# A selective scan between its projections and its output product: who builds the diagonal, how the loads are cut, and where the skip term and the gate are applied

### Which function is being tuned?

```python
x = x + mamba(layernorm(x), ...)     # the block that the change touches
x = x + attention_and_experts(layernorm(x), ...)

# mamba: batch 2, 2048 tokens, 256 features, d_inner 512, 16 states
xz = xn @ in_proj_w.T + in_proj_b
x_in, z = jnp.split(xz, 2, axis=-1)
xc = jax.nn.silu(causal_conv4(x_in, conv_w) + conv_b)
Bmat, Cmat = jnp.split(xc @ x_proj_w.T + x_proj_b, 2, axis=-1)
delta = jnp.clip(jax.nn.softplus(xc @ dt_proj_w.T + dt_proj_b), 0.0001, 10.0)
A = -jnp.exp(A_log)
flags = jnp.arange(L) % 16 == 15

def step(h, inp):
    d_t, B_t, C_t, x_t, flag = inp
    dA = jnp.exp(jnp.clip(d_t[..., None] * A, -10.0, 0.0))
    dBx = d_t[..., None] * B_t[:, None, :] * x_t[..., None]
    h = dA * h + dBx
    hn = jnp.maximum(jnp.linalg.norm(h, axis=-1, keepdims=True), 1e-06)
    scale = jnp.where(hn > 10.0, 10.0 / hn, 1.0)
    h = jnp.where(flag, h * scale, h)
    y_t = jnp.sum(C_t[:, None, :] * h, axis=-1) + D * x_t
    return (h, y_t)

y = scan(step) * jax.nn.silu(z)
out = y @ out_proj_w.T + out_proj_b
mamba = layernorm(residual + out, norm_alpha, norm_bias)
```

### What does the change do?

The diagonal is no longer made by GpSimd in the scan, from `bt` and a mask, but by VectorE in the projections: four operations of 128x816 for each batch row and turn, stored to DRAM and loaded again by the scan beside `ut`. The layouts in DRAM put the two batch rows next to each other, so a load of `ut` takes both at once, and C comes in one load for each half block, of which every partition reads one contiguous 8 KB run. The order of the loads in the queue changes. The skip term joins the eviction of y in the scan (two `scalar_tensor_tensor` in place of one copy), and GpSimd gates y in the last four steps of the block that follows. x and silu(z) are therefore loaded in the scan, at an offset of one token, and no longer behind it. VectorE still clips each whole step in one operation. At the start of the scan VectorE waits for the loads counted by `end_in`, the last ones of the first group.

```diff
                     sp.wait_ge(b_out, i * B + b + 1)
-                    sp.dma_start(scr["ct"][b, :, bass.ds(i * BLK + CH, BLK)], bc[b][NS:2 * NS, :])\
+                    sp.dma_start(scr["ct"][bass.ds(i * (2 * SUB), 2 * SUB), b].rearrange("h n t -> n h t"),
+                                 bc[b][NS:2 * NS, 0:BLK].rearrange("n (h t) -> n h t", t=TB // 2))\
                       .then_inc(bc_stored[b], 16)
-                    sp.wait_ge(b_lo, i * B + b + 1)
-                    for part in range(3):
-                        sp.dma_start(scr["bt"][part, b, bass.ds(i * BLK, BLK), :].rearrange("(a p) n -> p a n", p=P),
-                                     bt[b][:, :, part]).then_inc(bc_stored[b], 16)
                     if b == 0:
                         sp.wait_ge(dl_done, i * M2 + MI)
                         store("dl", dl[0], i, 0, dl_stored[0])
                 store_ut(i, 0)
+                for b in range(B):
+                    sp.wait_ge(dg_done, (i * B + b + 1) * SUB)
+                    for part in range(3):
+                        sp.dma_start(scr["dg"][part, bass.ds(i * BLK, BLK), b, :].rearrange("(a p) n -> p a n", p=P),
+                                     dg[b][:, :, part * NS:(part + 1) * NS, :].rearrange("p a n w -> p a (n w)"))\
+                          .then_inc(bc_stored[b], 16)
...
+            def diagonals(i, b):
+                dve.wait_ge(b_lo, i * B + b + 1)
+                for a in range(SUB):
+                    dve.tensor_tensor(dg[b][:, a], mask[:].unsqueeze(1).broadcast_to([P, 3 * NS, W1]),
+                                      bt[b][:, a].rearrange("p s n -> p (s n)").unsqueeze(2)
+                                      .broadcast_to([P, 3 * NS, W1]), ALU.mult).then_inc(dg_done, 1)
+
             def turn(i, first):
                 inputs(i, 0)
                 if not first:
...
                 products(i, 0, first)
                 steps(i, 1, first)
                 b_rests(i, 1)
+                diagonals(i, 0)
                 u_rests(i, 0, first)
+                diagonals(i, 1)
...
             def load_d(k, q):
-                sp.dma_start(dl[q][:], scr["dl"][:, :, :, bass.ds(k * TB, TB)])\
+                sp.dma_start(dl[q][:], scr["dl"][:, :, :, bass.ds(k * TB + CH, TB)])\
                   .then_inc(in_d[q], 16)
-            def load_b(k, q):
-                for j, (_, part) in enumerate(KCUT):
-                    for b in range(B):
-                        sp.dma_start(bt[q][j * CH:(j + 1) * CH, :, b, :],
-                                     scr["bt"][part, b, bass.ds(k * TB, TB), :].rearrange("(c t) n -> t c n", t=CH))\
-                          .then_inc(in_b[q], 16)
-
             def load_u(k, v):
-                for j, (part, _) in enumerate(KCUT):
-                    for b in range(B):
-                        sp.dma_start(ut[v][j * CH:(j + 1) * CH, :, b, :],
-                                     scr["ut"][part, b, bass.ds(k * TB + v * (TB // 2), TB // 2), :]
-                                     .rearrange("(c t) d -> t c d", t=CH)).then_inc(in_u[v], 16)
+                steps = bass.ds(k * TB + v * (TB // 2), TB // 2)
+                for j, (part, other) in enumerate(KCUT):
+                    for name, tile, cut in (("dg", diag[v], other), ("ut", ut[v], part)):
+                        sp.dma_start(tile[j * CH:(j + 1) * CH].rearrange("t c b d -> t c (b d)"),
+                                     scr[name][cut, steps].rearrange("(c t) b d -> t c (b d)", t=CH)).then_inc(in_u[v], 16)
             def load_c(k, v):
-                for b in range(B):
-                    sp.dma_start(ct[v][:, b], scr["ct"][b, :, bass.ds(k * TB + v * (TB // 2) + CH - 1, TB // 2)]
-                                 .unsqueeze(0).broadcast_to([P, NS, TB // 2])).then_inc(in_c[v], 16)
+                sp.dma_start(ct[v][:].rearrange("p b n t -> p (b n t)"),
+                             scr["ct"][bass.ds(2 * k + v, 1)].rearrange("h b n t -> h (b n t)")
+                             .broadcast_to([P, B * NS * (TB // 2)])).then_inc(in_c[v], 16)
             def store(k, q):
                 sp.dma_start(scr["ys"][:, :, :, bass.ds(k * TB, TB)], ys[q][:])\
                   .then_inc(stored[q], 16)
+            def load_x(k):
+                sp.dma_start(xg[:], scr["xc"][:, :, :, bass.ds(k * TB + CH - 1, TB)]).then_inc(in_x, 16)
+
+            def load_z(k):
+                sp.dma_start(zg[:], scr["zs"][:, :, :, bass.ds(k * TB + CH - 1, TB)]).then_inc(in_z, 16)
+
             def turn(k, u, m, first, last):
+                if not first:
+                    sp.wait_ge(fed, k * NH2)
+                    load_u(k, 1)
+                    sp.wait_ge(c_done, k * NH2)
+                    load_c(k, 1)
+                    if not (isinstance(k, int) and k == 1):
+                        sp.wait_ge(gated, MI * (k - 1))
+                        load_z(k - 1)
+                        store(k - 2, u)
+                    else:
+                        load_z(k - 1)
                 if more(k, 2):
                     sp.wait_ge(exp_done, (k + 1) * NSTR)
                     load_d(k + 2, u)
+                if not first:
+                    sp.wait_ge(y_out, 4 * k)
+                load_x(k)
                 if more(k, 1):
                     sp.wait_ge(fed, k * NH2 + NC_)
                     load_u(k + 1, 0)
                     sp.wait_ge(c_done, k * NH2 + NC_)
                     load_c(k + 1, 0)
-                if not first:
-                    sp.wait_ge(y_out, 4 * k)
-                    store(k - 1, 1 - u)
-                if more(k, 2):
-                    sp.wait_ge(diag_done, (k + 1) * NH2)
-                    load_b(k + 2, u)
-                if more(k, 1):
-                    sp.wait_ge(fed, (k + 1) * NH2)
-                    load_u(k + 1, 1)
-                    sp.wait_ge(c_done, (k + 1) * NH2)
-                    load_c(k + 1, 1)
             sp.dma_start(decay[:], w["a_log"]).then_inc(consts, 16)
-            sp.dma_start(mask[:], w["mask"]).then_inc(consts, 16)
             sp.dma_start(ident[:], w["ident"]).then_inc(consts, 16)
             load_d(0, 0)
-            load_b(0, 0)
             load_u(0, 0)
             load_c(0, 0)
             load_u(0, 1)
             load_c(0, 1)
             load_d(1, 1)
-            load_b(1, 1)
             for b in range(B):
-                sp.dma_start(c_end[:, b], scr["ct"][b, :, L:L + CH].unsqueeze(0).broadcast_to([P, NS, CH]))\
+                sp.dma_start(c_end[:, b], scr["ce"][b].unsqueeze(0).broadcast_to([P, NS, CH]))\
                   .then_inc(end_in, 16)
+            for name, tile in (("xc", x_end), ("zs", z_end)):
+                sp.dma_start(tile[:].rearrange("p m b t -> p (m b) t"),
+                             scr[name][:, :, :, L:L + CH].rearrange("p m b t -> p (m b) t")).then_inc(end_in, 16)
+            sp.dma_start(skip[:], w["skip"]).then_inc(end_in, 16)
...
             def feed(k, u, m, h):
                 v, c, b = h // NC_, h // 2, h % 2
-                s = k * NH2 + h
-                pe.wait_ge(diag_done, s + 1)
                 if h % NC_ == 0:
                     pe.wait_ge(in_u[v], IN_U * (2 * m + u + 1))
                 for d in range(MI):
...
                     cut = [x for x in (BLK, 2 * BLK) if lo < x < hi]
                     for x, y in zip([lo] + cut, cut + [hi]):
                         mm = pe.matmul(inp[b][:, x:y], ut[v][:, c % (NC_ // 2), b, d * P:(d + 1) * P],
-                                       diag[h % 4][:].rearrange("p n w -> p (n w)")[:, x - lo:y - lo],
+                                       diag[v][:, c % (NC_ // 2), b, x - lo:y - lo],
                                        start=True, stop=True)
...
                     dve.wait_ge(stored[u], 16 * m)
+                dve.wait_ge(in_x, 16 * (k + 1))
                 src = py[q][:].rearrange("p (m b t) -> p m b t", m=2, b=B)
-                dve.tensor_copy(ys[u][:, 2 * q:2 * q + 2, :, half * 64:half * 64 + 64],
-                                src[:, :, :, half * 64:half * 64 + 64]).then_inc(y_out, 1)
+                now = slice(half * 64, half * 64 + 64)
+                for d in range(2):
+                    last = dve.scalar_tensor_tensor(ys[u][:, 2 * q + d, :, now], xg[:, 2 * q + d, :, now],
+                                                    skip[:, 2 * q + d:2 * q + d + 1], src[:, d, :, now], ALU.mult, ALU.add)
+                last.then_inc(y_out, 1)
...
             dve.memset(tiny[:], 1e-30).then_inc(cleared, 1)
             dve.sem_inc(head_done, 2)
+            dve.wait_ge(end_in, 16 * (B + 3))
             for q in range(2):
                 dve.memset(ring_v[:, q * NC_:(q + 1) * NC_, :, :, 0], 0.0).then_inc(zero_done, 1)
             dve.wait_ge(a_done, 1)
...
-            def diagonal(k, u, m, h):
-
-                s = k * NH2 + h
-                if h == 0:
-                    pool.wait_ge(in_b[u], IN_B * (m + 1))
-                if not (isinstance(k, int) and k == 0 and h < 4):
```

(111 more changed lines are left out.)

51 lines of the change are left out of this document (24 added, 27 removed).

### Where does the old version spend its time?

One profiled execution on the slowest core, in us unless ns is written; L12 is line 12 of the kernel. 1 busy time (PEld: TensorE's weight loads), 2 busy tenths in 40 slices (PEclk: granted clock), 3 DMA queues, 4 the chain that ended last, 5 costly groups with the idle time before them and its releaser, 6 DMA issues. The chain is left out here.

```text
span 3484.7 us, 50911 instructions
## 1 busy us (share of the span) xinstructions
PE 2553.6 (73%) x14867; PEld 1517.7 (44%) x14955; DVE 2246.1 (64%) x3649; ACT 1620.4 (47%) x3281; POOL 1364.5 (39%) x1064
## 2 busy tenths in 40 slices
PE   6888347777777777435753999899899997438994
PEld 3333136776676677333320333333333332435662
DVE  6555289999999997264444777677677772431222
ACT  3333557666767661122210566566566666301220
POOL 0111168888888885552550121221221222240003
PEclk9999669999999999767875999999999998758997
DMA  3333345454545442721333010110110100341013
GB/s 123 111 110 110 89 73 87 82 85 79 85 82 85 79 79 42 263 84 67 111 103 91 9 33 25 55 33 25 55 33 25 54 5 5 111 160 39 32 33 109
DMA packets 362446, 258.07 MB, mean 74 GB/s; under 512 B 196288, under 2 KB 317504, under 8 KB 361376
## 3 DMA queue, kind: packets, MB, share of 16 engines
q1 hardware_dynamic: 353424, 238.74, 27.2%
q0 software_dynamic: 8848, 17.18, 1.6%
HBM read 166.32 MB, written 89.53 MB: 73 GB/s over the span
## 5 line engine op out<-in xcount | busy, mean ns | idle before, releaser
L1458 DVE TENSOR_REDUCE at_pmx<-at_p 128x1 f32<-128x512 f32 (+3 forms) x1280 | 725.4, 607 | 300.7 <-PE at_p L1314 148.9
L1437 ACT ACTIVATE at_p<-at_p 128x1024 f32<-128x1024 f32 (+3 forms) x640 | 543.7, 893 | 272.0 <-PE at_p L1380 148.0
L821 POOL TENSOR_TENSOR sc_ring<-sc_ring,sc_ct 128x1024 f32<-128x1024 f32 x256 | 560.2, 2188 | 213.8 <-DVE sc_ring L748 212.8
L777 DVE TENSOR_TENSOR_SCAN sc_ring<-sc_ring,sc_inp 128x1088 f32<-128x1088 f32 x256 | 615.7, 2405 | 0.0
L650 PE MATMUL sc_py<-sc_ring,sc_ident 128*128 128x128 f32 x4096 | 559.5, 294 | 3.1 <-POOL sc_ring L821 3.1
L1314 PE MATMUL at_p<-at_k,at_q 96*128 96x512 bf16 (+3 forms) x1280 | 432.0, 366 | 149.5 <-DMA at_v<-scr_v 74.9
L650 PEld LDWEIGHTS sc_py<-sc_ring,sc_ident 128*128 128x128 f32 x4096 | 522.2, 205 | 3.9 <-POOL sc_ring L821 3.3
L696 ACT ACTIVATE sc_ring<-sc_dl,sc_decay 128x256 f32<-128x256 f32 x1024 | 446.1, 499 | 24.4 <-DMA sc_dl<-scr_dl 18.6
L634 PE MATMUL sc_inp<-sc_diag,sc_ut 96*128 96x272 bf16 (+4 forms) x1536 | 183.2, 257 | 293.4 <-POOL sc_diag L806 219.5
L1294 POOL TENSOR_TENSOR at_first<-at_ob,at_rec 128x512 f32<-128x512 f32 x32 | 40.7, 1271 | 816.1 <-ACT at_rec L1420 816.1
L1314 PEld LDWEIGHTS at_p<-at_k,at_q 96*128 96x128 bf16 x1280 | 115.7, 97 | 541.6 <-DVE at_pmx L1458 418.3
(11 more groups left out here) (229 smaller groups left out, 3606.6 us busy)
## 6 DMA issues: line engine op xcount, KB each, us to landing
sc_ct<-scr_ct SPq DMA_DIRECT2D x64, 512.0 KB, 17.2
sc_ut<-scr_ut SPq DMA_DIRECT2D x384, 64.0 KB, 3.3
scr_ut<-pj_ut SPq DMA_DIRECT2D x24, 512.0 KB, 4.0
scr_zs<-pj_zs SPq DMA_DIRECT2D x8, 1024.0 KB, 4.5
scr_xc<-pj_xc SPq DMA_DIRECT2D x8, 1024.0 KB, 5.0
scr_dl<-pj_dl SPq DMA_DIRECT2D x8, 1024.0 KB, 4.5
sc_dl<-scr_dl SPq DMA_DIRECT2D x16, 512.0 KB, 20.6
scr_ys<-sc_ys SPq DMA_DIRECT2D x16, 512.0 KB, 17.8
```

The costliest lines, as they stand in the source:

```text
L777: dve.tensor_tensor_scan(flat, flat, inp[b][:, 0:WS], 0.0, ALU.mult, ALU.add).then_inc(scan_done, 1)
L821: pool.tensor_tensor(g, g, own, ALU.mult).then_inc(c_done, 1)
L1437: act.activation(pt[n % 2][:, 2 * s:2 * s + 2, dk * P:], p2[s][:, :, dk * P:], ACT.Exp, scale=float(HD) ** -0.5).then_inc(e_done, 1)
L1458: dve.tensor_reduce(pmx[:, qb % 2, a, j, kc:kc + 1], p1[j % 2][:, 0:width], AX.X, ALU.max)\
```

### How long did it take before?

| | us |
|---|---|
| median of 3 runs | 3486.93 (3485.93 to 3488.52) |
| the profiled execution, its own time | 3486.39 |
| its span in the trace | 3484.7 |
| VectorE busy in 437 to 1352 us, the scan's steps | 894.51 of 915 |
| GpSimd busy there | 724.87 |
| TensorE busy there | 666.96 |
| ScalarE busy there | 578.63 |
| TensorE busy in 1390 to 1530 us, most of the phase behind the scan | 69.53 of 140 |

### What was expected?

The prediction took VectorE to pace the scan without gaps, about 3.43 us a step. Its terms, -45 + 8 + 5 + 30 - 60 + 20 + 5, sum to -37 us, giving 3450 us, range 3412 to 3482.

### Faster or slower?

The edit saved 1.6% of the run time.

The changed kernel takes 3429.03 us (3424.77 to 3431.84, 4 runs) against 3486.43 before: ratio 0.9836, 95% interval 0.9819 to 0.9853, so 57.4 us less. Its profiled execution took 3431.84 us with a span of 3430.1, 54.6 less than that of before.

| stretch, us | before | after | difference | forecast |
|---|---|---|---|---|
| projections, to the first load of the scan | 367.35 | 388.72 | +21.4 | +20 |
| start of the scan, to the first clip | 31.13 | 61.30 | +30.2 | +30 |
| steps of the scan, to the end of the last scan instruction | 932.19 | 886.30 | -45.9 | -32 |
| tail of the scan, to the load of the output weights | 28.13 | 37.68 | +9.6 | +5 |
| product with the output weights, to its last addition | 130.79 | 68.72 | -62.1 | -60 |

The account below looks back on a forecast made before the run.

Parts of the forecast that it names:

- Seven steps of 0.23 us and two of 0.5 us: Scan steps: clip time saved per block where GpSimd's diagonal or a memset stretches it, 2.8 us times 16 blocks, minus 45.
- slow case: Whole kernel: larger first loads and extra x and z traffic delay the scan, clip's gain halved, 3525 us; slower had chance 0.12.
- Behind the scan: Phase back to tokens: two of three loads and TensorE's 68.1 us wait for the gate go, minus 60 us.
- Steps of the scan: Scan steps: shorter clips minus 45, outputs as two operations plus 8, late squares plus 5; -32 us in the table.
- main mechanism: Scan steps: VectorE sets the pace, and GpSimd's diagonal or memset stretches its clip to 0.90 or 1.84 us from 0.67.
- split output: Scan steps: each output becomes two operations instead of one, 0.13 us more, 64 times, plus 8 us.
- late squares: Scan steps: ScalarE's square may come too late for the shorter step, plus 5 us.
- The step that failed: Scan steps: VectorE's rows follow each other without a gap, one step about every 3.43 us.
- Start of the scan: Before the first clip: VectorE waits for every first load before negating decays, holding up 25.63 us of exponentials; plus 30 us.
- Projections: Projections: 32 VectorE diagonals of about 0.9 us, most delaying the exposed chain, about 5 us a turn, plus 20 us.
- Tail: End of the scan: gate and store after the last output, plus 5 us.

### Why the forecast of 3450 us held, and where its terms were off

The main cause: the change takes 62.1 us out of the phase behind the scan and 45.9 us out of the scan's steps, and gives 61.2 us back in the projections, at the start of the scan and in its tail. With 7.7 us less in code that it leaves alone, the traces differ by 54.6 us, and the medians went from 3486.43 to 3429.03 us, 57.4 less, where 37 less were forecast, in a range of 3412 to 3482. The total came out within the range in part by luck: the steps gave 14 us more than their terms and the unchanged code 8 us that no term held, while the tail cost 5 us more than its term. Two sums of the forecast do not come out of their own terms either. Seven steps of 0.23 us and two of 0.5 us make 2.6 us a block and not 2.8, so 42 us and not 45. Its slow case (60 us at the start, 32 us at later loads, half of the clip's gain, the other terms as they are) makes about 3534 us and not 3525. Both slips are small beside the range.

**Behind the scan (forecast -60, measured -62.1).** The forecast took away two of three loads, the skip term and the gate together, and did not say what each was worth. They are two costs. With x and silu(z) loaded there again but not used, the phase took 93.2 us against 68.7, its DMA engines 92% busy: 24.5 us are transfers. The remaining 37.6 of the former 130.8 are what is left when those are taken off; they go with the skip term on VectorE and the gate on GpSimd, which stood between each load and the matmuls that free its buffer. From the timelines of VectorE, GpSimd and TensorE in the kernel before:

```profile
1411.74 2.74 DVE L926 SCALAR_TENSOR_TENSOR bt_y<-bt_yx,bt_skip,bt_y 128x512 f32<-128x512 f32 x4 [14.29 <-DMA bt_yz<-scr_zs]
...
1414.56 4.50 POOL L902 TENSOR_TENSOR bt_y<-bt_y,bt_yz 128x2048 f32<-128x2048 f32 x1 [42.66 <-DVE bt_y L926]
...
1419.18 9.82 PE L890 MATMUL bt_ps<-bt_w,bt_y 128*128 128x256 f32 x32 [28.76 <-POOL bt_y L902]
```

The two take 2.74 and 4.50 us of every turn of a buffer, and such a turn took 28.4 to 29.6 us there and 20.1 to 20.8 with the same loads and no skip or gate. This part was not run by itself, so it is read from the traces and not shown by a run.

**Steps of the scan (forecast -32, measured -45.9).** The main mechanism was right: VectorE paces the steps, and GpSimd's diagonal and memset stretched its clip. With only the diagonal cut down in the kernel before, the clip fell from 0.90 to 0.69 us and its total from 241.2 to 198.3. The clip ends 0.54 or 0.55 us after the GpSimd operation that it met: in the changed kernel behind a memset that ended at 730.78 it ended at 731.32, behind a gate that ended at 758.31 at 758.85. That held, to 0.01 us, for 189 of the 226 clips that met one in the kernel before and for 67 of 68 in the changed kernel; in the others GpSimd ended within the clip's first 0.1 us, and the clip took its plain 0.67 to 0.68. So the two take turns, and do not share. The Trainium skill, page "SBUF — State Buffer", section "Who interferes with whom", says that a VectorE operation in a two-port mode, which `tensor_scalar` can enter, and a GpSimd one want the same port pair, and that whichever is issued second "fully blocks" until the first is done; the trace agrees for the clip, since almost a whole clip of 0.68 us is still to come when GpSimd ends. Of the terms, the clip gave 40.8 us (241.2 to 200.4) for a forecast of 45, the split output cost 10.5 (26.3 to 36.8 us busy) for 8, and the late squares that the forecast charged 5 for cost about 1 (their waits were 6.6 us in the steps before, 1.29 of which belong to the gap below, and are 6.4 now). The clip's gain lies in seven of the 16 steps of a block, by 0.22 us each, and in the two with a memset, by about 0.6 us each where 0.5 was forecast; three steps give 0.07 us back to the gate.

**The step that failed: that VectorE's operations in the steps follow each other without a gap.** The forecast read this off two steps in the middle of the scan, and so gave nothing for waits. Windows over the steps, before and changed (length; busy us and count of TensorE's matmuls, its weight loads, VectorE, ScalarE and GpSimd; granted clock; DMA share; GB/s):

```profile
436.98:1369.17 932.19, 680.93 (x5492) 623.96 (x5492) 911.48 (x1082) 582.58 (x1725) 738.37 (x536) 0.90 0.48 80
```
```profile
488.79:1375.09 886.30, 680.44 (x5492) 625.38 (x5492) 879.86 (x1143) 582.13 (x1725) 624.31 (x342) 0.91 0.55 112
```

VectorE was idle for 20.7 us of the steps before and for 6.4 us of the steps now. It stood 15.4 of the 20.7 us in the first block of the kernel before, at 464.73 and 466.88 us, waiting for ScalarE, and ScalarE for the delta of block 1, far back in the queue. The changed kernel has no such gap. Of the 45.9 us, 31.6 are busy time, of which the clip and the outputs account for 30.3 (-40.8 + 10.5), and 14.3 are idle time. It was not that one load's place: with it put early in the kernel before, the gap went but 8 us came back a block later, behind C, and the kernel gained 4 us in the steps. The loads as a whole were too slow: this one was issued 41.0 us into the phase before, 14.0 us into it in the changed kernel, and 38.6 us into it in the changed kernel with C in its old small pieces. Nor was it the longer start of the changed kernel that hid the gap: with that start cut back to 32.0 us, VectorE still had no gap over 0.9 us in the steps.

**What the loads are worth.** Outside the start of the scan the forecast booked the larger pieces as a risk, with nothing to gain. Those of C carry the change. With all of it in place but C in pieces of 256 bytes as before, the kernel took 3495.43 us, 66 more and 0.3% slower than the kernel before: C came late, GpSimd's products slid into the clips (234.9 us of clips against 200.4), and the start, where VectorE waits for all first loads, was 24.4 us longer. VectorE itself hardly waited more in the steps (8.3 us against 6.4). That fits the new order of the code, in which no diagonal that TensorE needs stands behind GpSimd's late product; no run tried that by itself. The joined loads of `ut` and the diagonal were not tried apart. The same 98.55 MB cost 632 us of all DMA engines instead of 489, and C's packets alone 281 instead of 98, for about 31.5 MB each. The Trainium skill, "DMA: Bandwidth & Descriptors", section "Why small descriptors are slow (HBM only)", gives a 256-byte descriptor about 27% overhead on an engine's bus; the trace agrees that small pieces cost more, but not in size, as the same bytes of C took 2.9 times as long, and a packet of 256 bytes (36.6 ns) no less than one of 512 (32.4 ns). With the diagonal cut down alone and the old loads the clips lost 42.9 us but the steps only 30.1, as GpSimd then waited 54.2 us for C, and VectorE's waits ahead of the head grew by 12.5.

**Start of the scan (+30, measured +30.2).** VectorE waits for the last of the first loads before it negates the decays, and 25.6 us of exponentials wait for that. With only this wait moved to the end of the scan the start took 32.0 us, the steps stayed at 884.9, and the kernel took 3403.31 us. The wait alone is the cost, not the loads. The size of 30 us was taken without a sum, so that it came out is luck: the forecast only held that the last of the first loads would be issued sooner than before, and it was, 28.7 us into the phase (at 456.24) instead of 59.3 (at 465.12).

**Projections (+20, measured +21.4).** Leaving 24 of the 32 diagonals out gave 15.2 us back with the stores kept, so it is VectorE's time. The estimate of 0.9 us for one was low (a set of four takes 3.86 or 4.98 us, 0.97 to 1.24 each), and a larger share of it hid than was forecast: about 20 of 35.4 us lie on the chain, where 20 of 28.8 were forecast.

**Tail (+5, measured +9.6).** Four gates, 2.76 us together, wait for the last eviction of y and stand ahead of GpSimd's last product, which TensorE needs for its last 32 matmuls. Windows around these (columns as above), before and changed:

```profile
1386.60:1390.50 3.90, 3.71 (x32) 3.65 (x32) 0.04 (x1) 0.00 (x0) 0.00 (x0) 0.99 0.46 135
```
```profile
1399.20:1406.30 7.10, 6.99 (x32) 6.90 (x32) 0.02 (x1) 0.00 (x0) 0.00 (x0) 0.50 0.25 74
```

TensorE stood 4.02 us before them instead of 0.61, and ran them at a granted clock of 0.50, which is 1.2 GHz, instead of 0.99: 6.99 us for 3.71. The order costs 3.4 us, the clock 3.3, and most of the rest lies in the sums ahead, 17.49 us instead of 14.63: they ran at a mean of 0.83 instead of 1.00, their first 6 us at 0.50, after TensorE had stood 4.08 us instead of 3.10.

**What stays open.** The code that the change leaves alone took 7.7 us less in the changed kernel's trace. Over the eight traces it took 1992.2 to 1995.1 us in the three that keep the old phases and 1986.5 to 1991.3 in the five that have the new ones. No run here tells why.

### What carries over to other kernels?

Ask of each operation that a second engine does beside the pacing one whether the two meet, and read it from where both end: here 0.22 us of meeting in seven of 16 steps and 0.6 us in two were worth 41 us. A faster pace needs its data sooner, so look at the loads' margin before counting such a gain, and list every gap of the pacing engine, also those of the first round, since one of 15 us was the largest miss of this forecast. Where a group of loads has one semaphore, look at who waits for it first: one line in the wrong place cost 29 us of the start, and 26 us of the kernel's time.

### What did the runs show of the hardware that was not expected?

A VectorE clip of 128x1024 f32 that met a GpSimd operation ended 0.54 to 0.55 us after it, whatever its own start, unless GpSimd ended in the clip's first 0.1 us: it took 0.98, 1.23 or 3.17 us and alone 0.68. TensorE did the same 32 matmuls in 3.71 us at a granted clock of 0.99 and in 6.99 at 0.50, after waiting 4.02 us in place of 0.61. A broadcast load of C of 1024 KB landed 7.1 us after its issue in the median when each partition read one run of 8 KB; two loads of 512 KB for the same half block, in runs of 256 bytes, took 18.7 us each, beside otherwise like traffic. C's packets of 256 bytes took 36.6 ns each there, beside 32.4 ns for the packets of 512 bytes, and its packets of 8 KB took 408 ns.
